# A graph-attention layer on one core: the leaky ReLU as u + c·max(u, 0) with pre-scaled weights, its linear part summed per head before the sort

## Chip, core and metric

One core of one Trainium2 chip runs the whole layer in one launch. The metric is the device time of the launch in microseconds. Three executions of the kernel before took 2129.59, 2129.82 and 2130.38 us; their median is 2129.82 us.

## What is computed

The reference, cut to what matters here (6,250 nodes, 100,000 edges, 128 features, 8 heads of 16; `h` is the layer-normed, rectified `x`):

```python
hidden = h[src] @ ni_w.T + ni_b + (h[dst] @ nj_w.T + nj_b) + (edge_features @ e_w.T + e_b)
hidden = jnp.where(hidden >= 0, hidden, 0.2 * hidden).reshape(E, 8, 16)
logits = jnp.einsum('ehd,hd->eh', hidden, attn_proj)
ex     = jnp.exp(logits - seg_max[src]);  scores = ex / denom[src]
msgs   = (concat([h[dst], edge_features]) @ msg_w.T + msg_b).reshape(E, 8, 16) * scores[..., None]
x      = x + segment_sum(msgs, src) @ out_w.T + out_b
```

Edges arrive sorted by `dst`; the softmax and the sum go by `src`.

## The kernel before

The kernel is a row of stages with a barrier between them.

**tables** normalises the nodes and projects them. What belongs to `src` stays in SBUF (`node_a`, three bf16 parts); what belongs to `dst` goes to a table in DRAM.

**buckets** counts edges per bucket of 128 source nodes and fixes where each bucket starts.

**edges** walks 196 groups of 512 edges. TensorE turns the edge features, multiplies them by `w_edge` (256 columns: hidden part and message part) and adds the `dst` rows with a one-hot product. ScalarE copies the result to a row buffer (`to_rows`, L872 to L875). VectorE makes one-hots, splits the window of the table into parts, and works out each edge's row in the sorted order (`find_place`, L973 to L994). GpSimd then scatters the rows with four indirect DMAs a group (L825). A row holds two halves, hidden and message, each of 128 values and 4 more, the first of which is the node's number: 264 floats. There are four row buffers (R = 4): `find_place` and `to_rows` wait until the scatter of four groups ago has landed.

**logits** walks the sorted rows in 224 groups of 512 edges with eight buffers (W = 8). SyncE loads the hidden half (two DMAs a group, L1037). GpSimd takes the node's number within its bucket (L1145, L1148). TensorE spreads it (L1089), ScalarE makes a one-hot of it in two steps (L1121, L1127). TensorE then sums, for each of the four tiles, three bf16 matmuls of the one-hot with `node_a` (L1107) and one f32 matmul of the identity with the loaded half row (L1110). ScalarE copies the sum out of PSUM (L1135), VectorE makes max(0.2 u, u) (L1175), GpSimd multiplies by the attention vector (L1155), VectorE sums over each head (L1181). The PSUM sums have four banks: `hidden` of a group waits for `leak` of the group four back.

**spread_of_logits**, **maxima** (skipped for these data), **sums** (exponential, weighting on GpSimd, one-hot matmul per node) and **output** follow; the change reaches them only by the distance between rows in DRAM.

The order of the work on every engine is written out by `staggered`: in slot u an engine runs each step for the group `lag` slots back, in the order of the list. For logits the lists are: TensorE spread at lag 0 and hidden at lag 2, ScalarE distance 0, one-hot 1, copy 3; GpSimd node_in_bucket 0, scale 5; VectorE leak 4, head_sums 6. Before the change every group takes its half row in on TensorE, since

```python
def on_tensor(u):
    return u >= 0
```

Of the kernel before, what the change touches and what calls it, by code (L numbers as in the profile page):

```python
# [41 lines left out]
SLOPE = 0.2  # L42


class Plan:


    def __init__(self, n_nodes, n_edges, dim, heads):
# [18 lines left out]
        self.HALF = dim + 4  # L67
# [33 lines left out]
def gnn_kernel(nc, x, src, dst, edge_attr, w_node, w_edge, w_out, ni_b, nj_b, e_b, msg_b, out_b,  # L101
# [5 lines left out]
    with ExitStack() as whole:  # L107
# [48 lines left out]
        t.attn = sb("attn", [P, D])  # L156
        t.out_bias = sb("out_bias", [P, D])
# [86 lines left out]
def tables(nc, pl, t):  # L244
    D, NT = pl.D, pl.NT
    META = pl.EG // 2
    with ExitStack() as ctx:
# [8 lines left out]
        bias_in = sb("bias_in", [P, 2, D])  # L256
        stats = sb("stats", [P, NT * 6])
# [21 lines left out]
        weights_loaded = sem("weights_loaded")  # L279
        bias_loaded = sem("bias_loaded")  # L280
# [21 lines left out]
        with nc.Block() as block:  # L302
# [84 lines left out]
            def _(pe):  # L387
# [10 lines left out]
                pe.wait_ge(weights_loaded, 16 * 5)  # L398
# [16 lines left out]
            def _(dve):  # L415
# [45 lines left out]
                chain.then(nc.vector.memset(bias[:, D:2 * D], 0.0))  # L461
                dve.wait_ge(std_ready, 1)
# [230 lines left out]
def edges(nc, pl, t):  # L693
# [8 lines left out]
    with ExitStack() as ctx:  # L702
# [32 lines left out]
        rows_ready, scattered, placed = map(sems, ("rows_ready", "scattered", "placed"))  # L735
# [29 lines left out]
        with nc.Block() as block:  # L765
# [32 lines left out]
            def _(pool):  # L798
# [20 lines left out]
                def scatter(after, u):  # L819
# [128 lines left out]
            def _(dve):  # L948
# [24 lines left out]
                def find_place(i, u):  # L973
# [19 lines left out]
                    v.tensor_copy(rows[:, u, D:J * pl.ROW:pl.ROW],  # L993
                                  t.id1[:, ds(col, J)]).then_inc(ids_ready[u], 1)  # L994

# [11 lines left out]
                def program(near):  # L1007
                    if near:
                        staggered(dve, N_IT, [(0, one_hot), (0, split_window), (0, split_rest),
                                              (1, find_place)])  # L1010
                    else:
                        staggered(dve, N_IT, [(1, find_place), (1, add_gathered)])
# [29 lines left out]
def logits(nc, pl, t):  # L1042
# [3 lines left out]
    with ExitStack() as ctx:  # L1046
# [3 lines left out]
        def sems(name):  # L1050
# [6 lines left out]
        hid = sb("hid", [P, W, J * D])  # L1057
        loaded, rel_ready, rel_spread, away_ready, one_t_ready = map(
            sems, ("half_loaded", "rel_ready", "rel_spread", "away_ready", "one_t_ready"))
        summed, evicted, leaky, scaled, logit_ready = map(  # L1060
            sems, ("hidden_summed", "hidden_evicted", "leaky_ready", "hidden_scaled",
# [6 lines left out]
        def on_tensor(u):  # L1068
            return u >= 0

        with nc.Block() as block:
            @block.sync
            def _(sp):
                rows_of = OfUnits(nc, sp, "row", t.unit_row, pl.E)

                def load(i, u):
                    starts = rows_of.of_group(i, u)
                    wait_used(sp, summed[u] if on_tensor(u) else evicted[u], i)
# [5 lines left out]
            def _(pe):  # L1084
# [29 lines left out]
                staggered(pe, N_IT, [(0, spread), (2, hidden)], W)  # L1114

            @block.scalar
            def _(act):
# [12 lines left out]
                def copy_hidden(i, u):  # L1130
                    if not on_tensor(u):
                        return
                    act.wait_ge(summed[u], i + 1)
                    wait_used(act, logit_ready[u], i)
                    nc.scalar.copy(hid[:, u, :], hid_ps[u]).then_inc(evicted[u], 1)  # L1135

                staggered(act, N_IT, [(0, distance), (1, one_hot), (3, copy_hidden)], W)

            @block.gpsimd
            def _(pool):  # L1140
                def node_in_bucket(i, u):
# [3 lines left out]
                    nc.gpsimd.tensor_tensor(rel_bf[:, u, :], half[:, u, D:J * H2:H2],  # L1145
                                            t.tile_base[:, ds(col, J)],
                                            ALU.subtract).then_inc(rel_ready[u], 1)
                    nc.gpsimd.tensor_tensor(t.rel[:, ds(col, J)], half[:, u, D:J * H2:H2],  # L1148
# [3 lines left out]
                def scale(i, u):  # L1152
                    pool.wait_ge(leaky[u], i + 1)
                    h = hid[:, u, :].rearrange("p (j d) -> p j d", j=J)
                    nc.gpsimd.tensor_tensor(h, h, under(t.attn[:, :], J), ALU.mult).then_inc(scaled[u], 1)  # L1155

                staggered(pool, N_IT, [(0, node_in_bucket), (5, scale)], W)

            @block.vector
            def _(dve):  # L1160
                v = nc.vector

                def add_half(i, u):
                    if on_tensor(u):
                        return
                    dve.wait_ge(summed[u], i + 1)
                    wait_used(dve, logit_ready[u], i)
                    v.tensor_tensor(hid[:, u, :].rearrange("p (j d) -> p j d", d=D),
                                    hid_ps[u].rearrange("p (j d) -> p j d", d=D),
                                    half[:, u, :].rearrange("p (j f) -> p j f", f=H2)[:, :, 0:D],  # L1170
                                    ALU.add).then_inc(evicted[u], 1)

                def leak(i, u):
                    dve.wait_ge(evicted[u], i + 1)
                    v.scalar_tensor_tensor(hid[:, u, :], hid_ps[u] if on_tensor(u) else hid[:, u, :],  # L1175
                                           SLOPE, hid[:, u, :],
                                           ALU.mult, ALU.max).then_inc(leaky[u], 1)

                def head_sums(i, u):
                    dve.wait_ge(scaled[u], i + 1)  # L1180
                    v.tensor_reduce(t.logits[:, ds((i * W + u) * J * H, J * H)],  # L1181
                                    hid[:, u, :].rearrange("p (k d) -> p k d", d=HD),
                                    AX.X, ALU.add).then_inc(logit_ready[u], 1)

                staggered(dve, N_IT, [(3, add_half), (4, leak), (6, head_sums)], W)
# [470 lines left out]
```

## Time and profile before

| | us |
|---|---|
| median of three runs | 2129.82 |
| the profiled execution | 2127.79 |
| its span, first to last instruction | 2125.9 |
| mean granted TensorE clock in it | 0.965 |
| stage tables and buckets (start to first scatter) | 221 |
| stage edges (first to last scatter) | 1024 |
| stage logits (first to last hidden matmul) | 485 |
| stage sums (first to last matmul) | 301 |

The stages follow one another, so each is read by itself: which engine has no idle time within it, and what the others wait for. A busy share over the whole span says little. Matmul durations overlap one another; how far apart their starts are tells TensorE's pace.

### The profile page before, as it was taken

What the parts mean: (1) busy time and instruction counts of PE and PEld (TensorE: products, weight loads), DVE (VectorE), ACT (ScalarE), POOL (GpSimd) and SP (SyncE); (2) the same over time, 40 slices, a digit from 0 to 9 for tenths busy, and PEclk for the clock granted to TensorE, in tenths of its full rate; (3) what the DMA queues carried; (4) which work ended last, traced back from release to release, by engine and by line L of the source; (5) the groups of instructions that cost most, each with busy time, mean ns of one, the idle gap of its engine ahead of it and who ended that gap; (6) DMA issues with size and microseconds to landing.
All of it is one profiled execution on the core that took longest, in us unless ns stands there. A gap on an engine that the chain in (4) does not pass through costs nothing. (4 is left out here: it accounts for less than half of the span.)

```text
span 2125.9 us, 55615 instructions
## 1 busy us (share of the span) xinstructions
PE 1701.6 (80%) x15239; PEld 1394.6 (66%) x15240; DVE 1288.7 (61%) x3224; ACT 900.2 (42%) x1552; POOL 1398.3 (66%) x1711
## 2 busy tenths in 40 slices
PE   0553988888888888888888839999999982888887
PEld 0221766666666666666666639999999972777776
DVE  2984655555555555555555505655555565888887
ACT  0110434433343333443333428888888861222222
POOL 0000677777777777777777747777777762777775
PEclk9986999999999999999999969999999996999999
DMA  3111555555555555555555435555555525777773
GB/s 95 64 59 22 181 178 177 182 176 184 177 178 179 183 177 178 178 177 180 179 182 178 155 104 128 126 125 125 125 124 126 125 74 153 197 194 196 193 194 102
DMA packets 358292, 320.56 MB, mean 151 GB/s; under 512 B 36058, under 2 KB 304668, under 8 KB 358258
## 3 DMA queue, kind: packets, MB, share of 16 engines
q1 hardware_dynamic: 258402, 184.34, 32.6%
q0 software_dynamic: 37632, 105.65, 13.5%
q10 hardware_dynamic: 62224, 30.16, 5.8%
q8 instruction: 15, 0.25, 0.1%
q14 instruction: 19, 0.16, 0.0%
HBM read 204.39 MB, written 116.00 MB: 151 GB/s over the span
## 5 line engine op out<-in xcount | busy, mean ns | idle before, releaser
L825 POOL DMA_INDIRECT sorted_rows<-rows,place x784 | 784.7, 1001 | 249.9 <-issue 184.6
L930 PE MATMUL psum<-w_edge,feat_t 128*128 128x256 f32 x1568 | 478.5, 387 | 0.0
L875 ACT COPY rows<-psum 128x1024 f32<-128x1024 f32 x196 | 198.5, 1013 | 573.0 <-DMA sorted_rows<-rows,place 358.4
L936 PE MATMUL psum<-windows,dst_hot_t 128*128 128x256 bf16 x2352 | 396.4, 276 | 0.0
L1110 PE MATMUL psum<-half,ident 128*128 128x128 f32 x1792 | 393.0, 301 | 0.0
L1155 POOL TENSOR_TENSOR hid<-hid,attn 128x512 f32<-128x512 f32 x224 | 285.6, 1275 | 131.8 <-DVE hid L1175 131.8
L1477 PE MATMUL psum<-wm,one_s 128*128 128x136 f32 x1792 | 267.0, 292 | 58.6 <-DVE one_s L1495 27.8
L936 PEld LDWEIGHTS psum<-windows,dst_hot_t 128*128 128x128 bf16 x2352 | 227.7, 97 | 128.9 <-issue 1.5
L1462 POOL TENSOR_TENSOR wm<-msg,wm 128x512 f32<-128x512 f32 x224 | 236.0, 1059 | 105.0 <-ACT wm L1440 59.7
L1175 DVE SCALAR_TENSOR_TENSOR hid<-psum,hid 128x512 f32<-128x512 f32 x224 | 154.9, 692 | 235.0 <-ACT hid L1135 235.0
L1477 PEld LDWEIGHTS psum<-wm,one_s 128*128 128x128 f32 x1792 | 223.6, 190 | 102.0 <-issue 98.6
L991 DVE TENSOR_TENSOR place<-place_f,pad_off 128x4 int32<-128x4 f32 x196 | 33.2, 169 | 396.4 <-DMA sorted_rows<-rows,place 395.9
L1110 PEld LDWEIGHTS psum<-half,ident 128*128 128x128 f32 x1792 | 271.2, 191 | 0.0
L1107 PE MATMUL psum<-nodes,one_t 128*128 x1792 | 255.3, 220 | 0.0
L930 PEld LDWEIGHTS psum<-w_edge,feat_t 128*128 128x128 f32 x1568 | 237.3, 189 | 10.9
L1121 ACT ACTIVATE away<-psum,less_p 128x512 bf16<-128x512 f32 x224 | 153.9, 687 | 119.7 <-PE psum L1089 119.7
L900 PE MATMUL psum<-ident_bf,dst_hot 128*128 128x128 bf16 x784 | 78.1, 222 | 156.8 <-DVE dst_hot L957 156.8
L1107 PE MATMUL psum<-node_a,one_t 128*128 x896 | 199.2, 222 | 2.2
L900 PEld LDWEIGHTS psum<-ident_bf,dst_hot 128*128 128x128 bf16 x784 | 45.6, 98 | 199.9 <-DVE dst_hot L957 199.5
L1440 ACT ACTIVATE wm<-shared,less_top 128x32 f32 (+1 forms) x224 | 71.9, 321 | 239.8 <-PE psum L1477 238.6
L1507 DVE TENSOR_TENSOR nodes<-nodes,psum 128x136 f32 x448 | 131.7, 294 | 52.2 <-PE psum L1477 13.8
L1127 ACT ACTIVATE one_t<-away,ones 128x512 bf16<-128x512 bf16 x224 | 159.4, 711 | 0.0
(166 smaller groups left out, 2629.1 us busy)
## 6 DMA issues: line engine op xcount, KB each, us to landing
half<-sorted_rows SPq DMA_DIRECT2D x448, 132.0 KB, 2.6
feat<-in_edge_attr SPq DMA_DIRECT2D x195, 256.0 KB, 3.2
msg<-sorted_rows ACTq DMA_DIRECT2D x224, 128.0 KB, 3.3
msg<-sorted_rows SPq DMA_DIRECT2D x224, 128.0 KB, 3.3
windows<-dst_table SPq DMA_DIRECT2D x196, 128.0 KB, 2.2
sorted_rows<-rows,place POOLq DMA_INDIRECT x784
dst_table<-bm_out SPq DMA_DIRECT2D x50, 128.0 KB, 1.7
out<-node_a SPq DMA_DIRECT2D x12, 256.0 KB
```

The costliest lines, as they stand in the source:

```text
L825: nc.gpsimd.indirect_dma_start(out=t.rows[:, :], out_offset=bass.IndirectOffsetOnAxis(ap=place[:, u, j:j + 1], axis=0), in_=rows[:, u, j * ...
L875: nc.scalar.copy(rows_view(u), prod_view(u)).then_inc(rows_ready[u], 1)
L930: last = nc.tensor.matmul(to, feat_t[:, u % 2, j * P:(j + 1) * P], t.w_edge[:, :], start=True, stop=not near)
L936: last = nc.tensor.matmul(to, dst_hot_t[:, u % 2, j * P:(j + 1) * P], part, start=False, stop=k == 2)
L1107: last = nc.tensor.matmul(to, one_t[:, u, j * P:(j + 1) * P], part, start=k == 0, stop=k == 2 and not on_tensor(u))
L1110: last = nc.tensor.matmul(to, t.ident[:, :], half[:, u, j * H2:j * H2 + D], start=False, stop=True)
L1121: nc.scalar.activation(away[:, u % 2, :], rel_ps[u], ACT.Abs, bias=t.less_p[:, :]).then_inc(away_ready[u], 1)
L1127: nc.scalar.activation(one_t[:, u, :], away[:, u % 2, :], ACT.Relu, bias=t.ones[:, 0:1], scale=-1.0).then_inc(one_t_ready[u], 1)
L1155: nc.gpsimd.tensor_tensor(h, h, under(t.attn[:, :], J), ALU.mult).then_inc(scaled[u], 1)
L1175: v.scalar_tensor_tensor(hid[:, u, :], hid_ps[u] if on_tensor(u) else hid[:, u, :], SLOPE, hid[:, u, :], ALU.mult, ALU.max).then_inc(leaky ...
L1462: nc.gpsimd.tensor_tensor(tiles[:, :, 0:D].rearrange("p j (h d) -> p j h d", d=HD), msg[:, u, :].rearrange("p (j h d) -> p j h d", j=J, d=HD),
L1477: last = nc.tensor.matmul(sum_ps[u][:, (j // K) * WM:(j // K + 1) * WM], one[:, u, j * P:(j + 1) * P], wm[:, u % 4, j * WM:(j + 1) * WM], ...
```

## The change

The leaky ReLU times the attention vector a is rewritten. With s = min(0.2 a, a), the value a·leaky(v) equals u + c·max(u, 0), where u = s·v, and c is 4 for positive a and -0.8 for negative a (`bend`). The scale s is multiplied once into the weights and biases of the hidden part. The sum over a head then splits in two: the sum of u over the head, which is linear, and the sum of c·max(u, 0).

```diff
+RISE = 1.0 / SLOPE - 1.0
+FALL = 1.0 - SLOPE
-        self.HALF = dim + 4
+        self.LIN = dim
+        self.ID = dim + heads
+        self.HALF = dim + heads + 4
...
+                dve.wait_ge(weights_loaded, 16 * 5)
+                chain.then(nc.vector.scalar_tensor_tensor(slope[:, :], t.attn[:, :], SLOPE, t.attn[:, :],
+                                                          ALU.mult, ALU.min))
+                nc.vector.tensor_tensor(bias[:, 0:D], bias[:, 0:D], slope[:, :], ALU.mult)
...
+                nc.vector.tensor_copy(fall[:, 0:1], t.bend[:, 0:1]).then_inc(weights_scaled, 1)
...
-                pe.wait_ge(weights_loaded, 16 * 5)
+                pe.wait_ge(weights_scaled, 1)
```

In **edges** the linear part of the edge (its own and its `dst` node's) is summed per head by VectorE into 8 new floats of the row, ahead of the next group's row numbers; the scatter waits for it. A row has 280 floats instead of 264.

```diff
+                    pool.wait_ge(line_ready[u], after)
                     for j in range(J):
                         nc.gpsimd.indirect_dma_start(
...
+                def line(i, u):
+                    dve.wait_ge(rows_ready[u], i + 1)
+                    tiles = rows[:, u, :].rearrange("p (j f) -> p j f", f=pl.ROW)
+                    v.tensor_reduce(tiles[:, :, pl.LIN:pl.LIN + pl.H],
+                                    tiles[:, :, 0:D].rearrange("p j (h d) -> p j h d", d=pl.HD),
+                                    AX.X, ALU.add).then_inc(line_ready[u], 1)
...
                         staggered(dve, N_IT, [(0, one_hot), (0, split_window), (0, split_rest),
-                                              (1, find_place)])
+                                              (2, line), (1, find_place)])
```

The order list of VectorE in edges, one slot in the steady part, before (L957 is the one-hot, L964 and L969 the two splits, L978 to L993 `find_place`):

```order
L957 TENSOR_TENSOR dst_hot<-dst_rel,lane_bf 128x512
L964 TENSOR_TENSOR windows<-windows 128x256
L969 TENSOR_TENSOR windows<-windows 128x256
L978 TENSOR_TENSOR rank<-psum,next_row 128x200
L982 TENSOR_TENSOR next_row<-next_row,psum 128x50
L984 TENSOR_TENSOR rank<-rank,shared 128x200
L987 TENSOR_REDUCE place_f<-rank 128x4
L991 TENSOR_TENSOR place<-place_f,pad_off 128x4
L993 COPY rows<-id 128x4
```

and the same slot in the changed kernel:

```order
L982 TENSOR_TENSOR dst_hot<-dst_rel,lane_bf 128x512
L989 TENSOR_TENSOR windows<-windows 128x256
L994 TENSOR_TENSOR windows<-windows 128x256
L1024 TENSOR_REDUCE rows<-rows 128x4x8
L1003 TENSOR_TENSOR rank<-psum,next_row 128x200
L1007 TENSOR_TENSOR next_row<-next_row,psum 128x50
L1009 TENSOR_TENSOR rank<-rank,shared 128x200
L1012 TENSOR_REDUCE place_f<-rank 128x4
L1016 TENSOR_TENSOR place<-place_f,pad_off 128x4
L1018 COPY rows<-id 128x4
```

One reduce per group is new, between the splits of group g and the row numbers of group g-1; it belongs to group g-2.

In **logits** ScalarE's copy and GpSimd's multiplication are gone. VectorE reads u from PSUM and writes c·max(u, 0), sums it per head, and adds the linear part, which GpSimd has copied out of the loaded row; the row buffer is free once TensorE (or VectorE) and GpSimd have read it. In every fourth group TensorE leaves the half row out, and VectorE adds it into PSUM instead.

```diff
         def on_tensor(u):
-            return u >= 0
+            return u % 4 != 3
...
-                    wait_used(sp, summed[u] if on_tensor(u) else evicted[u], i)
+                    wait_used(sp, summed[u] if on_tensor(u) else half_added[u], i)
+                    wait_used(sp, line_kept[u], i)
...
-                    wait_back(pe, leaky if on_tensor(u) else evicted, i, u, 4)
+                    wait_back(pe, bent_ready, i, u, 4)
...
-                staggered(pe, N_IT, [(0, spread), (2, hidden)], W)
+                staggered(pe, N_IT, [(0, spread), (3, hidden)], W)
...
-                staggered(act, N_IT, [(0, distance), (1, one_hot), (3, copy_hidden)], W)
+                staggered(act, N_IT, [(0, distance), (1, one_hot)], W)
...
+                def keep_line(i, u):
+                    nc.gpsimd.tensor_copy(
+                        t.logits[:, ds((i * W + u) * J * H, J * H)].rearrange("p (j h) -> p j h", j=J),
+                        half[:, u, :].rearrange("p (j f) -> p j f", f=H2)[:, :, pl.LIN:pl.LIN + H]
+                        ).then_inc(line_kept[u], 1)
...
-                staggered(pool, N_IT, [(0, node_in_bucket), (5, scale)], W)
+                staggered(pool, N_IT, [(0, node_in_bucket), (0, keep_line)], W)
...
+                    v.tensor_tensor(tiles, tiles,
+                                    half[:, u, :].rearrange("p (j f) -> p j f", f=H2)[:, :, 0:D],
+                                    ALU.add).then_inc(half_added[u], 1)
+
+                def bend(i, u):
+                    dve.wait_ge(summed[u] if on_tensor(u) else half_added[u], i + 1)
+                    wait_used(dve, bends_ready[u], i)
+                    v.scalar_tensor_tensor(bent[:, u, :].rearrange("p (j d) -> p j d", d=D),
+                                           hid_ps[u].rearrange("p (j d) -> p j d", d=D),
+                                           0.0, under(t.bend[:, :], J), ALU.max,
+                                           ALU.mult).then_inc(bent_ready[u], 1)
...
-                staggered(dve, N_IT, [(3, add_half), (4, leak), (6, head_sums)], W)
+                staggered(dve, N_IT, [(4, add_half), (5, bend), (6, head_bends), (7, add_line)], W)
```

TensorE's rows in logits, one group before (L1089 is the spread, L1107 the one-hot matmuls, L1110 the half row; the rows between matmuls are register work of its sequencer):

```order
L1089 MATMUL psum<-ident_bf,rel_bf 128x128 x4
L1028 ISA
L1107 MATMUL psum<-node_a,one_t 128x128
L1107 REGISTER_ALU
L1107 MATMUL psum<-nodes,one_t 128x128
L1107 ISA
L1107 MATMUL psum<-nodes,one_t 128x128
L1110 MATMUL psum<-half,ident 128x128
L1107 MATMUL psum<-node_a,one_t 128x128
L1107 MATMUL psum<-nodes,one_t 128x128 x2
L1110 MATMUL psum<-half,ident 128x128
```

and the fourth group of the changed kernel (L1123 the spread, L1141 the one-hot matmuls):

```order
L1123 MATMUL psum<-ident_bf,rel_bf 128x128 x4
L1060 ISA
L1141 MATMUL psum<-node_a,one_t 128x128
L1141 REGISTER_ALU
L1141 MATMUL psum<-nodes,one_t 128x128
L1141 ISA
L1141 MATMUL psum<-nodes,one_t 128x128
L1141 MATMUL psum<-node_a,one_t 128x128
L1141 MATMUL psum<-nodes,one_t 128x128 x2
```

In that group the four f32 matmuls (one after every third bf16 matmul) are gone; the other three groups keep them. VectorE's rows of a fourth group in the changed kernel (L1196 adds the half row, L1203 bends, L1211 sums per head, L1218 adds the linear part; before, a slot was L1175 and L1181 alone):

```order
L1196 TENSOR_TENSOR psum<-psum,half 128x512
L1203 SCALAR_TENSOR_TENSOR bent<-psum,attn 128x512
L1211 TENSOR_REDUCE bends<-bent 128x32
L1218 TENSOR_TENSOR shared<-shared,bends 128x32
```

The last row, of 32 values a partition, stands in every slot, the first in one of four.

## Rows read from the trace of the kernel before

**Rows 1.** The profiled run by stretches: engine busy, clock, DMA share
```profile
core 0: us, PE busy (x) PEld busy (x) DVE busy (x) ACT busy (x) POOL busy (x), PEclk, DMA share, GB/s
...
221.00:1245.00 1024.00, 846.57 (x7575) 658.29 (x7573) 557.30 (x1745) 402.44 (x582) 784.66 (x784) 0.99 0.54 177
...
1261.00:1746.00 485.00, 482.82 (x5361) 449.23 (x5360) 284.98 (x444) 394.28 (x668) 350.62 (x665) 1.00 0.51 123
1746.00:1792.00 46.00, 1.04 (x4) 0.69 (x4) 27.04 (x21) 3.22 (x7) 3.33 (x4) 0.55 0.42 113
```
**Rows 2.** Groups by line: busy and mean ns | idle before, releaser
```profile
L825 POOL DMA_INDIRECT sorted_rows<-rows,place x784 | 784.7, 1001 | 249.9 <-issue 184.6 <-ACT rows L875 50.3 <-DVE rows L993 14.6
```
**Rows 3.** Waits, whole run: who for whom, us in total, times, longest
```profile
DVE place L991 <- DMA sorted_rows<-rows,place: 395.9, 188, 3.8
...
POOL sorted_rows L825 <- DVE rows L993: 14.6, 48, 0.3
```
**Rows 4.** Timeline of edges, GpSimd and others around one group
```profile
704.47 1.01 ACT L875 COPY rows<-psum 128x1024 f32<-128x1024 f32 x1 [2.64 <-PE psum L936]
...
704.49 0.19 DVE L991 TENSOR_TENSOR place<-place_f,pad_off 128x4 int32<-128x4 f32 x1 [1.72 <-DMA sorted_rows<-rows,place]
...
705.16 0.33 SPq L772 DMA_DIRECT2D windows<-dst_table  x1
...
706.03 0.34 SPq L778 DMA_DIRECT2D feat<-in_edge_attr  x1
...
710.25 0.69 DVE L957 TENSOR_TENSOR dst_hot<-dst_rel,lane_bf 128x512 bf16<-128x512 bf16 x1
...
710.91 1.22 POOL L825 DMA_INDIRECT sorted_rows<-rows,place  x1 [0.30 <-issue]
712.44 0.98 POOL L825 DMA_INDIRECT sorted_rows<-rows,place  x1 [0.30 <-issue]
```
**Rows 5.** Groups by line in logits, 1300 to 1600 us
```profile
L1110 PE MATMUL psum<-half,ident 128*128 128x128 f32 x1110 | 242.4, 300 | 0.0
...
L1127 ACT ACTIVATE one_t<-away,ones 128x512 bf16<-128x512 bf16 x140 | 99.6, 711 | 0.0
L1175 DVE SCALAR_TENSOR_TENSOR hid<-psum,hid 128x512 f32<-128x512 f32 x139 | 96.1, 692 | 122.4 <-ACT hid L1135 122.4
L1121 ACT ACTIVATE away<-psum,less_p 128x512 bf16<-128x512 f32 x139 | 95.5, 687 | 54.0 <-PE psum L1089 54.0
L1181 DVE TENSOR_REDUCE shared<-hid 128x512 f32 x139 | 93.9, 676 | 0.0
```
**Rows 6.** Timeline of TensorE in logits: starts of spreads and matmuls
```profile
1735.40 0.39 PE L1089 MATMUL psum<-ident_bf,rel_bf 128*128 128x128 bf16 x4
...
1736.07 0.22 PE L1107 MATMUL psum<-node_a,one_t 128*128 x1
...
1736.24 0.44 PE L1110 MATMUL psum<-half,ident 128*128 128x128 f32 x2
1736.51 0.22 PE L1107 MATMUL psum<-node_a,one_t 128*128 x1
...
1737.41 0.39 PE L1089 MATMUL psum<-ident_bf,rel_bf 128*128 128x128 bf16 x4
...
1739.72 0.39 PE L1089 MATMUL psum<-ident_bf,rel_bf 128*128 128x128 bf16 x4
```
**Rows 7.** L1037's DMA issues, their landing, what SyncE's queue waited for
```profile
L1037 SPq DMA_DIRECT2D half<-sorted_rows x448: 542/543/981, 1252.5 to 1729.8; - x150
...
L1037 SPq DMA_DIRECT2D msg<-sorted_rows x224: 560/566/1363, 1782.9 to 2079.0; - x112
...
DMA to landing us min/median/max: 2.4/2.8/11.9
...
SPq L1037 <- PE psum L1110: 77.4, 184, 0.5
```
**Rows 8.** Groups by line, whole run: nearest to the new small steps
```profile
L982 DVE TENSOR_TENSOR next_row<-next_row,psum 128x50 f32<-128x50 f32 x196 | 40.7, 207 | 6.8
...
L1617 DVE TENSOR_TENSOR node_a<-node_a,psum 128x512 f32<-128x512 f32 (+1 forms) x13 | 8.6, 667 | 4.8 <-PE psum L1576 4.6
...
L459 DVE TENSOR_TENSOR bias<-bias,bias_in 128x128 f32<-128x128 f32 x1 | 0.3, 293 | 0.0
```

More of the change, by code:

```diff
@@ L156, in gnn_kernel @@
         t.attn = sb("attn", [P, D])
+        t.bend = t.attn
         t.out_bias = sb("out_bias", [P, D])
@@ L256, in tables @@
         bias_in = sb("bias_in", [P, 2, D])
+        slope = sb("slope", [P, D])
+        fall = sb("fall", [P, D])
         stats = sb("stats", [P, NT * 6])
@@ L461, in _ @@
                 chain.then(nc.vector.memset(bias[:, D:2 * D], 0.0))
+                dve.wait_ge(weights_loaded, 16 * 5)
+                chain.then(nc.vector.scalar_tensor_tensor(slope[:, :], t.attn[:, :], SLOPE, t.attn[:, :],
+                                                          ALU.mult, ALU.min))
+                nc.vector.tensor_tensor(bias[:, 0:D], bias[:, 0:D], slope[:, :], ALU.mult)
+                nc.vector.tensor_tensor(t.w_edge[:, 0:D], t.w_edge[:, 0:D], slope[:, :], ALU.mult)
+                nc.vector.tensor_scalar(fall[:, :], t.attn[:, :], 0.0, FALL, ALU.is_lt, ALU.mult)
+                chain.then(nc.vector.tensor_tensor(
+                    w_node[:, 0:2 * D].rearrange("p (k d) -> p k d", k=2),
+                    w_node[:, 0:2 * D].rearrange("p (k d) -> p k d", k=2),
+                    under(slope[:, :], 2), ALU.mult))
+                chain.then(nc.vector.tensor_scalar(t.bend[:, :], t.attn[:, :], 0.0, RISE, ALU.is_gt, ALU.mult))
+                chain.then(nc.vector.tensor_tensor(t.bend[:, :], t.bend[:, :], fall[:, :],
+                                                   ALU.subtract))
+                nc.vector.tensor_copy(fall[:, 0:1], t.bend[:, 0:1]).then_inc(weights_scaled, 1)
                 dve.wait_ge(std_ready, 1)
@@ L1144, in node_in_bucket @@
                     wait_used(pool, rel_spread[u], i)
[L1145 removed]
+                    nc.gpsimd.tensor_tensor(rel_bf[:, u, :], half[:, u, pl.ID:J * H2:H2],
                                             t.tile_base[:, ds(col, J)],
                                             ALU.subtract).then_inc(rel_ready[u], 1)
[L1148 removed]
+                    nc.gpsimd.tensor_tensor(t.rel[:, ds(col, J)], half[:, u, pl.ID:J * H2:H2],
                                             t.tile_base[:, ds(col, J)],
                                             ALU.subtract)
[L1152 to L1155, printed above, removed]
[L1157 removed]
+                def keep_line(i, u):
[4 more added lines that the diff above has]
+                staggered(pool, N_IT, [(0, node_in_bucket), (0, keep_line)], W)
             @block.vector
@@ L1166, in add_half @@
                     dve.wait_ge(summed[u], i + 1)
-                    wait_used(dve, logit_ready[u], i)
[L1168 to L1177, printed above, removed]
@@ new lines, in head_bends, with add_line @@
+                def head_bends(i, u):
+                    dve.wait_ge(bent_ready[u], i + 1)
+                    wait_used(dve, logit_ready[u], i)
+                    v.tensor_reduce(bends[:, u, :], bent[:, u, :].rearrange("p (k d) -> p k d", d=HD),
+                                    AX.X, ALU.add).then_inc(bends_ready[u], 1)
+                def add_line(i, u):
+                    dve.wait_ge(bends_ready[u], i + 1)
+                    dve.wait_ge(line_kept[u], i + 1)
+                    at = ds((i * W + u) * J * H, J * H)
+                    v.tensor_tensor(t.logits[:, at], t.logits[:, at], bends[:, u, :],
+                                    ALU.add).then_inc(logit_ready[u], 1)
```

27 lines of the change are left out of this document (10 added, 17 removed).

## The prediction

> **What bounds the kernel now.** I read the run by stretches first, to see which stage the edits fall in and which engine is full there. In logits TensorE is busy for 482.8 of 485 us, VectorE for 285, ScalarE for 394, GpSimd for 351 [rows 1]: logits ends when TensorE does. In edges GpSimd has 784 scatters of 1.001 us; its idle time before them, 249.9 us over 784, is 0.32 us each [rows 2], and where a view names a releaser other than "issue" the gap is the same (14.6 us in 48 times, [rows 3]; 0.30 behind each in [rows 4]). So GpSimd never really waits: 4 x (0.98 + 0.30) = 5.1 us, plus some longer ones, make 1024 / 196 = 5.22 us a group.
>
> Then the timeline of TensorE in logits for its pace. Spreads start at 1735.40, 1737.41 and 1739.72: groups take 2.01 and 2.31 us in turn (the longer loads bucket numbers), mean 2.16 [rows 6]. 1110 f32 matmul records in 300 us, eight a group, say the same: 2.16 [rows 5]. Within a tile, 0.44 us from one L1107 to the next (1736.07 to 1736.51), the f32 part starts after 0.17 us, so the half row costs 0.27 us a tile.
>
> Last SyncE's queue in logits. Its DMA issues take 0.543 us, two a group; it waits for TensorE 77.4 us in all, from 1252.5 to 1729.8 [rows 7]. So its own work is (477.3 - 77.4) / 223 = 1.79 us a group. It is the second bound, and close.
>
> **The change part by part.**
>
> *Logits, TensorE.* Three groups of four stay; the fourth loses 4 x 0.27 = 1.08 us. A four costs 2 x 2.31 + 2.01 + (2.01 - 1.08) = 7.56 us, or 1.89 a group. Bounds: 1.89 if register work hides behind the shorter run of matmuls, 2.16 if nothing is gained.
>
> *Logits, SyncE.* It gets one more wait a group (`line_kept`). No row prices it; from 0 (hidden) to 0.1 us. I take 0.06: 1.85 us. The half row grows from 528 to 560 bytes, but issue doesn't go by bytes: rows of 528 bytes took 0.543, of 512 bytes 0.566 [rows 7].
>
> *Logits, VectorE.* The bend is a step like L1175 (0.692), the head sum like L1181 (0.676) [rows 5]. Adding the line, 128x32, lies just under L982's 128x50 (0.207): 0.20. Adding the half row is like L1617 (0.667), in one of four: 0.17 [rows 8]. Sum 1.74 us by durations, less by starts, under 1.89. The order gives each step its input one slot early, and bend of g-4, which `hidden` of g waits for, runs two slots ahead of it.
>
> *Logits, the others.* ScalarE keeps 0.687 + 0.711 = 1.40 [rows 5]; its copy and GpSimd's multiplication were beside TensorE and give nothing by going. GpSimd gets a copy of 32 values where it had a multiplication of 512. The buffer loop is 8 x 1.9 = 15 us; issue 1.4, landing 2.8 [rows 7], spread and three slots 7, hidden 1.8 and the fourth group's 0.7 on VectorE make about 14, so it closes, without much left.
>
> TensorE at 1.89 and SyncE at 1.85 in a closed loop do not give exactly 1.89; I take 1.93. Gain: 224 x (2.16 - 1.93) = **-51.5 us**. The hidden matmuls start one slot later: **+1.9**. After TensorE's last group VectorE has half row, bend, two sums and the line to finish: **+1.0**.
>
> *Tables.* VectorE gets eight small ops ahead of the first normalised tile. Three hang on each other at about 0.29 (L459, 0.293, [rows 8]), the others overlap: **+2.1**. Bounds 1 and 4.
>
> *Edges, VectorE.* The new reduce has the input size of L1181: 0.68 us. VectorE waits 395.9 us in 188 groups, 2.1 us each, for a landing before it writes row numbers [rows 3]. The reduce goes ahead of that wait and is eaten by it: 0; if the cover were gone, 196 x 0.68 = 133 us.
>
> *Edges, the scatter's new wait.* At 704.49 VectorE is released by the landing of group g-4 [rows 4]. Between g-4 and g GpSimd has three groups, 15.6 us of scatters. ScalarE has the rows 1.0 us after the release; the line is ready after one-hot, two splits and reduce, some 2.8 us after. GpSimd reaches g some 12 us after. So the wait is met in the steady part. Only the first group pays: **+1.0**.
>
> *Edges, the scatter itself.* Rows grow from 1056 to 1120 bytes, 6.06%. No row shows an indirect DMA of another size. Bounds: 0, and the whole step in proportion, 784 x 1.285 x 0.0606 = +61 us. A gain is excluded, since the count stays. I take 0: the nearest pair, SyncE's issues of 128 and 256 KB with 128 pieces each, take 0.33 and 0.34 [rows 4]. Against me stands that those come from another kind of queue. The Trainium skill ("Perfetto Trace Analysis", section "DMA Instruction — SWDGE (GPSIMD)") says that such an instruction's profiled time is the making of descriptors and not the moving of data; by that rule the term is 0 as well, and by plain proportion the sum would be 61 us worse.
>
> *Edges, collisions.* The scatter at 710.91, which starts while VectorE's bf16 one-hot L957 still runs, took 1.22 us, its neighbour 0.98 [rows 4]. Over 784 the mean is 1.001, so 16 us are lost this way; the new reduce doesn't move L957, which still follows the landing. Bounds 0 and as much again: ±16. The Trainium skill ("SBUF — State Buffer", "Who interferes with whom") holds that a tensor_tensor leaves descriptor making alone and a reduce never contends. The trace contradicts its first half. If the reduce stalled scatters as L957 does, the sum would be up to 16 us worse.
>
> *The rest.* Loads of messages keep 512 bytes. TensorE's clock is at 0.55 of full between logits and sums [rows 1]; where it rises again may move by some us: ±7.
>
> Sum: -51.5 + 1.9 + 1.0 + 2.1 + 1.0 = -45.5. The profiled execution took 2127.79 us (span 2125.9), 2.0 below the median of 2129.82. So 2082.3 in its terms, **2084 us** against the median.
>
> **The rivals.**
>
> *SyncE or VectorE becomes the bound of logits.* The added wait costs more than 0.06, or VectorE's four steps don't overlap (1.74 plus their waits). For it: the second bound is within 4% of the first, and the buffer loop has about 1 us left. Against: VectorE's steps now start 0.6 us apart. At 2.01 us a group: 224 x 0.08 = 18 us more, 2102; up to 2112. Chance 0.20.
>
> *The scatter goes by bytes, and the kernel is slower.* Place: L825, which edges is made of. Price: 78 ns a step at full proportion, +61 us: 2145. It decides from 45.5 / 784 = 58 ns a scatter on. For it: every ns on L825 is paid 784 times, with nothing to hide it. Against: the issue rows above. Chance 0.05.
>
> *The change doesn't relieve TensorE.* Register work between the matmuls fills the fourth group, and the pace stays 2.16. Then only the additions are left: 2136. Chance 0.03. In this case ScalarE's and GpSimd's lost work would show as idle time and nothing else.
>
> *The line is on the path of the scatter*, because GpSimd doesn't run as far behind as I read: at least the reduce in every group, +133 us, 2217. Chance 0.01.
>
> *TensorE runs at its bare 1.89, and phases of clock and collisions turn out well*: 2066 or so. Chance 0.04.
>
> **How the numbers follow.** My forecast has 0.67 and by itself reaches from 2072 to 2096 (a pace of 1.89 to 1.97, tables ±2, half of the collision term). With the first rival the range is **2070 to 2110**, which leaves out the slow cases and the edges of the fast ones. About 0.2%, 4 us, is what a measurement of this kernel can tell from no change. Faster takes in the forecast, the first and the last rival: 0.90 (0.67 + 0.20 + 0.04, less the partial byte price); within 0.2%: 0.03, where the scatter pays about 6% on its busy time alone; slower: 0.07.
>
> **What would show it.** Scatter mean near 1.00 us and stage edges near 1024 us, or the third term is wrong; above 1.06 the slower rival has come true. In logits 224 groups at 1.89 to 1.97 us, TensorE still without idle time, SyncE's wait for TensorE near 20 us instead of 77. VectorE busy 1.7 to 1.75 us a group, its wait for landings in edges down from 2.1 to about 1.4 us. If TensorE shows idle time before the spread, SyncE or the loop of eight buffers has taken over. If the fourth group takes more than 1.1 us on TensorE, register work fills it. Logits shorter than 420 us or longer than 455 us would make the forecast wrong.

## The result, and the profile after

The changed kernel took 2066.40 us (median of four runs, 2064.96 to 2067.23), the kernel before on the same chip 2129.95 us (four runs, 2129.59 to 2130.38). The ratio is 0.9701, 95% interval 0.9684 to 0.9718: 63.5 us less, where 45.5 were forecast, and below the range of 2070 to 2110.

The profiled execution took 2066.94 us, span 2065.2, so 60.7 us less span than before. The page of the changed kernel, span and busy times:

```profile
span 2065.2 us, 55791 instructions
...
PE 1626.5 (79%) x14791; PEld 1333.1 (65%) x14792; DVE 1448.0 (70%) x3708; ACT 793.2 (38%) x1328; POOL 1155.8 (56%) x1711
```

The stretches of edges and logits, and the gap before sums (columns as in [rows 1]):

```profile
222.00:1245.00 1023.00, 847.90 (x7583) 659.96 (x7580) 671.90 (x1945) 403.55 (x584) 782.85 (x782) 0.99 0.56 183
1261.00:1683.00 422.00, 407.94 (x4912) 386.61 (x4913) 326.72 (x717) 289.88 (x448) 110.46 (x669) 0.99 0.63 151
1683.00:1730.00 47.00, 1.85 (x17) 1.28 (x16) 28.86 (x28) 2.73 (x6) 0.51 (x1) 0.54 0.41 108
```

Edges is as long as in [rows 1]. Logits is 422 us instead of 485, and TensorE is no longer full in it (407.94 of 422). The granted clock, the column after the busy times, is nearly the same in both kernels: 0.99 against 1.00 in logits and 0.54 against 0.55 in the gap. So the clock does not explain the gain. The spread matmuls of each kernel in logits (before, then after; minimum, median and maximum in ns, first and last start):

```profile
L1089 PE MATMUL psum<-ident_bf,rel_bf x896: 219/219/314, 1256.4 to 1739.9; 128*128 128x128 bf16 x180
```
```profile
L1123 PE MATMUL psum<-ident_bf,rel_bf x896: 216/220/315, 1259.9 to 1677.4; 128*128 128x128 bf16 x180
```

From the first group's spread to the last group's it is 483.3 and 417.3 us over 223 intervals: 2.167 and 1.872 us a group. With the other marks, the whole difference in us, each entry rounded by itself:

| between | before | after | difference |
|---|---|---|---|
| start to first spread of logits | 1256.4 | 1259.9 | +3.5 |
| first to last spread | 483.3 | 417.3 | -66.0 |
| last spread to first sums matmul | 52.2 | 53.4 | +1.2 |
| sums | 301.0 | 301.1 | +0.2 |
| last sums matmul to the end | 33.1 | 33.4 | +0.3 |
| span | 2125.9 | 2065.2 | -60.7 |

The waits of the changed kernel (who for whom, us in all, times, longest), against [rows 3]:

```profile
POOL rel_bf L1172 <- DMA half<-sorted_rows: 318.0, 224, 11.8
...
DVE place L1016 <- DMA sorted_rows<-rows,place: 289.9, 186, 2.9
...
ACT away L1155 <- PE psum L1123: 153.9, 169, 29.8
```

The first row had this counterpart in the kernel before:

```profile
POOL rel_bf L1145 <- DMA half<-sorted_rows: 18.3, 6, 11.6
```

In each of the 224 groups of logits GpSimd now waits for the load to land. SyncE's queue hardly waits for TensorE any more: where [rows 7] has 77.4 us, the changed kernel has

```profile
SPq L1069 <- PE psum L1144: 0.7, 1, 0.7
```

So the loop of eight buffers does not hold the loads back either. SyncE's queue in 30 us of logits, with its small register work between the issues left out:

```profile
1495.97 28.76 SPq L1069 DMA_DIRECT2D half<-sorted_rows  x32
```

32 issues are 16 groups. Over the stage (first and last start, duration min/median/max):

```profile
L1069 SPq DMA_DIRECT2D half<-sorted_rows x448: 542/543/1302, 1255.9 to 1673.7; - x150
```

417.8 us over 223 is 1.87 us a group, the same as the pace of the spreads. So the first reading was: **SyncE's issue sets the pace of logits at 1.87**. That left a question. The prediction has three groups of four at TensorE's 2.2 on average; how can the whole be at 1.87 and TensorE idle?

### The profile page after: what moved, and what is told of

Read it like the earlier page. It is cut to its first block and busy times, and to the rows that moved or that the text cites. A ratio compares the mean times of both kernels' runs of the same rounds, so it can differ in the third digit from the quotient of the medians.

```text
span 2065.2 us, 55791 instructions
## 1 busy us (share of the span) xinstructions
PE 1626.5 (79%) x14791; PEld 1333.1 (65%) x14792; DVE 1448.0 (70%) x3708; ACT 793.2 (38%) x1328; POOL 1155.8 (56%) x1711
## 5 line engine op out<-in xcount | busy, mean ns | idle before, releaser
L850 POOL DMA_INDIRECT sorted_rows<-rows,place x784 | 785.1, 1001 | 250.2 <-issue 166.8
L1144 PE MATMUL psum<-half,ident 128*128 128x128 f32 x1344 | 295.5, 302 | 0.0
L1016 DVE TENSOR_TENSOR place<-place_f,pad_off 128x4 int32<-128x4 f32 x196 | 32.2, 164 | 291.1 <-DMA sorted_rows<-rows,place 289.9
L1141 PE MATMUL psum<-nodes,one_t 128*128 x1792 | 234.3, 219 | 0.0
L1172 POOL TENSOR_TENSOR rel_bf<-half,tile_base 128x4 bf16<-128x4 f32 x224 | 44.4, 198 | 318.0 <-DMA half<-sorted_rows 318.0
L1144 PEld LDWEIGHTS psum<-half,ident 128*128 128x128 f32 x1344 | 203.7, 192 | 0.0
L1141 PE MATMUL psum<-node_a,one_t 128*128 x896 | 190.7, 222 | 11.6 <-issue 10.3
L1203 DVE SCALAR_TENSOR_TENSOR bent<-psum,attn 128x512 f32<-128x512 f32 x224 | 153.0, 683 | 43.4 <-PE psum L1144 42.7
L925 PEld LDWEIGHTS psum<-ident_bf,dst_hot 128*128 128x128 bf16 x784 | 45.5, 98 | 201.8 <-DVE dst_hot L982 201.5
```

Of the source, the lines that this page charges most:

```text
L850: nc.gpsimd.indirect_dma_start(out=t.rows[:, :], out_offset=bass.IndirectOffsetOnAxis(ap=place[:, u, j:j + 1], axis=0), in_=rows[:, u, j * ...
L1141: last = nc.tensor.matmul(to, one_t[:, u, j * P:(j + 1) * P], part, start=k == 0, stop=k == 2 and not on_tensor(u))
L1144: last = nc.tensor.matmul(to, t.ident[:, :], half[:, u, j * H2:j * H2 + D], start=False, stop=True)
L1203: v.scalar_tensor_tensor(bent[:, u, :].rearrange("p (j d) -> p j d", d=D), hid_ps[u].rearrange("p (j d) -> p j d", d=D), 0.0, under(t.bend ...
```

## The experiments

Ratios are against the kernel before, run on the same chip as the variant. On the three chips of the experiments it took 2125.7 to 2126.7 us (medians), 3 to 4 us less than beside the result, so ratios are to be compared and not microseconds. "Period" is the mean distance from one group's spread to the next, from the first group to the last. "Pattern" is the same by place in a round of four groups, without the first and last 16 groups.

### The lag alone, in the kernel before (before_lag3)

```diff
-                staggered(pe, N_IT, [(0, spread), (2, hidden)], W)
+                staggered(pe, N_IT, [(0, spread), (3, hidden)], W)
```

and the consumers one slot later (copy 4, scale 6, VectorE 4, 5, 7).

> The kernel before, with the hidden matmuls of logits one slot later (lag 3 instead of 2), and every step behind them one slot later too; all arithmetic as before. Theory L (before, TensorE's sequencer stood waiting for ScalarE's one-hot and so did its register load in the open; one slot more lets the load run ahead): groups of 2.01 us each instead of 2.01 and 2.31 in turn, so logits shorter by about 224 x 0.15 = 33 us and a time near 2097. Theory Q (the whole gain of the change is the fourth group's missing f32 matmuls, and the load's 0.30 us is work): 2129 to 2132.

Measured: 2094.59 us (2093.89 to 2095.51), ratio 0.9852 [0.9835, 0.9868]. The lag gives 31 us by itself. All groups take 2.01 us; the 2.31 is gone. TensorE's spread here:

```profile
L1089 PE MATMUL psum<-ident_bf,rel_bf x896: 219/219/314, 1254.4 to 1704.8; 128*128 128x128 bf16 x180
```

What was the 0.30? Every second group TensorE's sequencer loads four bucket numbers into registers (`of_group`). That load in the kernel before, over the run and then within 1402 to 1405 us (last: first and last start):

```profile
L1026 PEldq TENSOR_LOAD <-unit_bucket x112: 327/332/354, 1259.8 to 1741.5; - x112
...
L1026 PEldq TENSOR_LOAD <-unit_bucket x1: 330/330/330, 1404.2 to 1404.2; - x1
```

and around it, in the timeline of the same stretch:

```profile
1402.28 0.39 PE L1089 MATMUL psum<-ident_bf,rel_bf 128*128 128x128 bf16 x4
...
1403.29 0.71 ACT L1127 ACTIVATE one_t<-away,ones 128x512 bf16<-128x512 bf16 x1
...
1404.30 0.39 PE L1089 MATMUL psum<-ident_bf,rel_bf 128*128 128x128 bf16 x4
...
1404.69 0.10 PEld L1107 LDWEIGHTS psum<-node_a,one_t 128*128 128x128 bf16 x1 [0.18 <-issue]
```

The one-hot that the next group needs ends at 1404.00. The sequencer has stood at its wait for it until then, so the load begins only at 1404.2, and the first matmul starts 0.39 us after the spread instead of 0.22 (0.17 late); the next two matmuls, with register operations between them, are together another 0.12 late. With lag 3 the same load stands at 1502.6, in the middle of the matmuls of the group before:

```profile
L1026 PEldq TENSOR_LOAD <-unit_bucket x1: 330/330/330, 1502.6 to 1502.6; - x1
```
```profile
1501.64 0.39 PE L1089 MATMUL psum<-ident_bf,rel_bf 128*128 128x128 bf16 x4
1501.86 0.22 PE L1107 MATMUL psum<-node_a,one_t 128*128 x1
...
1502.65 0.71 ACT L1127 ACTIVATE one_t<-away,ones 128x512 bf16<-128x512 bf16 x1
...
1503.65 0.39 PE L1089 MATMUL psum<-ident_bf,rel_bf 128*128 128x128 bf16 x4
```

Here the one-hot that runs from 1502.65 to 1503.36 is needed a slot later than the spread at 1503.65; the wait is met when the sequencer comes to it. So 0.30 us in every other group were an exposed register load with the register operations behind it: 112 x 0.30 = 34 us by this account, and the stretch of the spreads is 33 us shorter (450.2 us instead of 483.3).

The busy time of [rows 1], 482.82 of 485 us, could not show this. The four matmuls of the spread at 1404.30 are drawn as busy until 1404.69, exactly where the late matmul begins.

### The changed kernel with the old lag (after_lag2)

```diff
-                staggered(pe, N_IT, [(0, spread), (3, hidden)], W)
+                staggered(pe, N_IT, [(0, spread), (2, hidden)], W)
...
-                staggered(dve, N_IT, [(4, add_half), (5, bend), (6, head_bends), (7, add_line)], W)
+                staggered(dve, N_IT, [(3, add_half), (4, bend), (5, head_bends), (6, add_line)], W)
```

> The changed kernel with the hidden matmuls back at lag 2 and VectorE's four steps one slot earlier. Theory L: the one-hot is late again for every group, and worst behind the short fourth group, so logits grows by at least 33 us, perhaps 45, and the time is 2100 to 2112. Rival (SyncE's queue alone sets the pace of the changed kernel, the lag is indifferent): 2064 to 2069.

Measured: 2127.07 us (2125.23 to 2128.39), ratio 1.0005 [0.9996, 1.0015]. A miss: part of the gain was expected to be left, and none is. The period is 2.166, the pattern 2.32, 0.91, 3.41, 2.01. The short group is as short as hoped, and the next gives it back whole: 0.91 + 3.41 = 4.32, the same as 2.01 + 2.31 before. Timeline of that place:

```profile
1502.40 0.39 PE L1123 MATMUL psum<-ident_bf,rel_bf 128*128 128x128 bf16 x4
...
1503.31 0.38 PE L1123 MATMUL psum<-ident_bf,rel_bf 128*128 128x128 bf16 x4
...
1504.81 0.23 PE L1141 MATMUL psum<-node_a,one_t 128*128 x1 [1.11 <-ACT one_t L1161]
```

TensorE is at the next group 1.1 us sooner and finds no one-hot, for ScalarE's two steps (0.69 and 0.71 us) started only behind the spread of 1502.40, at 1502.82, and ended at 1504.12. The register load follows, the first matmul starts at 1504.81, and with 1.91 us of hidden matmuls the spread after it starts at 1506.72: 4.32 us for two groups. At lag 2 this loop of spread, distance, one-hot, register load and hidden sets the pace, and work taken off TensorE within it buys a wait.

### The rewrite alone (after_rewrite_only)

Lag 2 as above, and every half row on TensorE.

```diff
         def on_tensor(u):
-            return u % 4 != 3
+            return u >= 0
```

> The changed kernel with hidden back at lag 2 and every half row on TensorE: what is left of the change is the rewritten arithmetic, without ScalarE's copy and GpSimd's multiplication. Theory L: TensorE keeps 2.16 us a group, since its late one-hot and its exposed register load are as in the kernel before; the time is 0 to 5 us above before. Rival C (the missing copy makes ScalarE's one-hot come earlier, and the load runs ahead by that): up to 30 us below before.

Measured: 2126.72 us (2124.92 to 2127.86), ratio 1.0000 [0.999, 1.0009]; pattern 2.32, 2.01, 2.31, 2.01, as before. The rewriting of the leaky ReLU takes work from ScalarE and GpSimd, adds a reduce in edges and 64 bytes to a row, and nets nothing at this lag; the next run shows the same at lag 3.

### The changed kernel with every half row on TensorE (after_all_tensor)

The same one-line edit, with lag 3 kept.

> The changed kernel with every half row added on TensorE, none on VectorE. Theory L: TensorE sets the pace again at 2.01 us a group instead of 1.87, so logits is longer by 224 x 0.14 = 31 us and the time is near 2098. Theory Q (lag worth nothing, load still exposed): 2.16 a group, 65 us longer, near 2131.

Measured: 2094.79 us (2094.53 to 2095.1), ratio 0.9853 [0.9837, 0.987], all groups at 2.01: the result of before_lag3 over again. The four runs make a table of two by two:

| | half rows all on TensorE | one in four on VectorE |
|---|---|---|
| lag 2 | 1.0000 | 1.0005 |
| lag 3 | 0.9853 | 0.9704 (after_again, below) |

One in four on VectorE is worth nothing at lag 2 and 0.0149 (32 us) at lag 3.

### Half of the loads on another queue (after_split_load, after_split_ahead)

If SyncE's issue is the bound at 1.87, giving one of the two issues of a group to ScalarE must lower the pace; if TensorE is, it must not. First:

```diff
-                    load_units(t, sp, starts, range(Q), u, half, 0, H2, loaded)
+                    load_units(t, sp, starts, range(0, Q, 2), u, half, 0, H2, loaded)
...
+                def load(i, u):
+                    starts = rows_of.of_group(i, u)
+                    wait_used(act, summed[u] if on_tensor(u) else half_added[u], i)
+                    wait_used(act, line_kept[u], i)
+                    load_units(t, act, starts, range(1, Q, 2), u, half, 0, H2, loaded)
...
-                staggered(act, N_IT, [(0, distance), (1, one_hot)], W)
+                staggered(act, N_IT, [(0, load), (0, distance), (1, one_hot)], W)
```

> The changed kernel with one of the two half-row DMAs of a group issued on ScalarE's queue instead of SyncE's. Theory S (SyncE's issue of 1.87 us a group is now the bound of logits): TensorE's own pace shows, about (3 x 2.01 + 0.96)/4 = 1.75 plus some exposed load, 1.75 to 1.82 us a group, so 11 to 27 us less, 2040 to 2055. Rival (TensorE with its exposed register load is the bound at 1.87): 2063 to 2069. Against both, ScalarE waits in order for its loads, which could delay one-hots: then slower than 2069.

Measured: 2568.52 us, ratio 1.2085 [1.2065, 1.2105], a period of 4.127. The experiment was built wrong: ScalarE issues the load of a group and goes straight on to `distance` of the same group, which needs the data, so all landings stand in ScalarE's path. Its timeline and the wait behind it:

```profile
1504.10 0.69 ACT L1163 ACTIVATE away<-psum,less_p 128x512 bf16<-128x512 f32 x1 [3.11 <-PE psum L1123]
1504.51 0.55 ACTq L1069 DMA_DIRECT2D half<-sorted_rows  x1
```
```profile
POOL rel_bf L1180 <- DMA half<-sorted_rows: 821.5, 224, 11.4
```

This run says nothing about the bound of the changed kernel. So once more, with the load three slots ahead of its use:

```diff
-                staggered(act, N_IT, [(0, load), (0, distance), (1, one_hot)], W)
+                staggered(act, N_IT, [(0, load), (3, distance), (4, one_hot)], W)
```

> As the run with the split loads (half of SyncE's half-row DMAs on ScalarE's queue), but ScalarE's two one-hot steps stand three slots behind its load, so that the load is issued ahead of the work that depends on it. That run took 4.13 us a group, since ScalarE's load of a group stood right before the step that needs it. Theory S (SyncE's 1.87 us issue is the bound of the changed kernel): 1.75 to 1.82 us a group, 2036 to 2051 against a changed kernel near 2062 on this chip. Rival (TensorE with its register load is the bound): no change within 3 us.

Measured: 2033.39 us (2032.34 to 2035.09), ratio 0.9563 [0.9547, 0.9579]; period 1.736, pattern 2.01, 2.01, 0.91, 2.01, a little faster than expected. SyncE's issue was the bound: bytes, buffers and all arithmetic are as in the changed kernel, and only the place of one issue and ScalarE's order differ. With one issue a group SyncE waits again:

```profile
SPq L1069 <- PE psum L1144: 97.5, 109, 3.2
...
SPq L1069 <- DVE psum L1204: 42.9, 54, 0.8
```

and (2.01 + 2.01 + 0.91 + 2.01) / 4 = 1.735 is TensorE's own pace: 2.01 is its group in before_lag3, and 0.91 the group without the half row.

### One half row in two on VectorE (after_half_vector, after_split_half)

```diff
         def on_tensor(u):
-            return u % 4 != 3
+            return u % 2 == 0
```

> The changed kernel with every second half row added on VectorE instead of every fourth. Theory S: TensorE falls to about (2.01 + 0.96)/2 = 1.5 us a group, but SyncE still issues a group in 1.87, so no gain: within 3 us of the changed kernel. Rival T (TensorE is the bound of the changed kernel): up to 0.2 us a group, 45 us less. Rival V (VectorE, 1.51 us by starts and 0.15 more, is the bound): some us slower.

Measured: 2063.57 us (2063.2 to 2063.88), ratio 0.9705 [0.9689, 0.9721], period 1.867. A second short group gives nothing while SyncE issues both loads, which tells the same from the other side. With the split load of after_split_ahead as well:

> The changed kernel with the split loads three slots ahead, and every second half row on VectorE. With SyncE and ScalarE sharing the issues TensorE paces at 1.74 us a group with one half row in four on VectorE. With two in four TensorE's own pace is near 1.5, and VectorE's is 0.60 + 0.60 + 0.11 + 0.30 = 1.61 by starts: VectorE becomes the bound at 1.61 to 1.70, 9 to 28 us less than the run with split loads alone. If ScalarE's one-hot steps behind TensorE's short groups are late, 1.74 or more, and no gain.

Measured: **2000.93 us** (1998.82 to 2001.8), ratio 0.9408 [0.9392, 0.9423]; period 1.595, some us better than expected. This is the best version, 126 us under the kernel before on its chip. 300 us within its logits (columns as in [rows 1]) and VectorE's groups of rows in them:

```profile
1300.00:1600.00 300.00, 299.63 (x3788) 278.33 (x3785) 300.00 (x662) 245.42 (x379) 93.91 (x567) 1.00 0.68 181
```
```profile
L1211 DVE SCALAR_TENSOR_TENSOR bent<-psum,attn 128x512 f32<-128x512 f32 x189 | 147.9, 783 | 0.0
...
L1204 DVE TENSOR_TENSOR psum<-psum,half 128x512 f32<-128x512 f32 x95 | 75.4, 793 | 0.0
L1226 DVE TENSOR_TENSOR shared<-shared,bends 128x32 f32 x189 | 53.4, 282 | 0.0
```

VectorE is never idle. TensorE's busy time is full as well, but its pattern (0.91, 2.26, 0.94, 2.27) has 0.25 us more in every second group than its own 2.01, so TensorE is not at its own pace. VectorE is the likely next bound; no run takes work off it to show that.

### The reduce behind the row numbers (after_line_last)

```diff
-                                              (2, line), (1, find_place)])
+                                              (1, find_place), (2, line)])
```

> The changed kernel with VectorE's line step in edges behind the row numbers of the group before instead of ahead of them; the line then stands behind a wait for a landing. If GpSimd runs some 12 us behind its sequencer, as I read it: no change within 3 us. If the line is near the path of the scatter, each group waits up to the 1.4 us of VectorE's landing wait and edges grows by 50 us or more.

Measured: 2082.18 us (2081.28 to 2085.4), ratio 0.9795 [0.9779, 0.9812]: 19 us slower than the changed kernel, between the two expectations and by neither of their reasons. Edges takes 1043.8 us from its first scatter to its last, 20.9 more, with scatters of the same median:

```profile
L850 POOL DMA_INDIRECT sorted_rows<-rows,place x784: 972/973/1506, 221.1 to 1264.9; - x196
```

The mean is 1028 ns here and 1001 in the changed kernel, and 784 x 27 ns = 21 us is the whole loss. The gap between scatters stays 0.30, so nobody waits; single scatters are longer. Which ones, the timeline shows:

```profile
804.74 0.68 DVE L1024 TENSOR_REDUCE rows<-rows 128x32 f32<-128x512 f32 x1
805.34 0.68 DVE L982 TENSOR_TENSOR dst_hot<-dst_rel,lane_bf 128x512 bf16<-128x512 bf16 x1
805.41 1.45 POOL L850 DMA_INDIRECT sorted_rows<-rows,place  x1 [0.30 <-issue]
...
807.17 0.97 POOL L850 DMA_INDIRECT sorted_rows<-rows,place  x1 [0.30 <-issue]
```

The row numbers follow a landing, and landings are in step with GpSimd. Put between them and the one-hot L982, the reduce shifts the one-hot by 0.6 us, onto the start of the next scatter. Over all 784 scatters 142 start while L982 runs, with a mean of 1225 ns; in the changed kernel 94, with 1145; in the kernel before 98, with 1136. Against the median of 973 that is 36 us lost instead of 16, which is nearly all of the 21. Scatters that start while the reduce runs alone have 973 (94 of them in the changed kernel, 51 here). So the reduce by itself does no harm, and where it stands does, by what it moves. That the one-hot is the cause is read from these coincidences in time; no run changes the one-hot itself.

### The longer row alone (before_wide_rows)

```diff
-        self.HALF = dim + 4
+        self.HALF = dim + 12
```

in the kernel before, for rows of 280 floats.

> The kernel before with 280 floats a row instead of 264 (8 unused floats in each half), all else as before. The scatter's median was 981 ns at 264 and 973 ns in the changed kernel at 280. If row size does it, the median here is 973 and the stage up to 6 us shorter; if the new step does, it stays 981. By bytes (my rival on record) it would be 1041 and 47 us more. The loads of logits grow by 6% too: no effect expected, within 3 us.

Measured: 2131.11 us (2129.26 to 2133.87), ratio 1.0023 [1.0013, 1.0033], some 5 us. The scatter of 1120-byte rows, in the kernel before:

```profile
L825 POOL DMA_INDIRECT sorted_rows<-rows,place x784: 979/980/1534, 219.2 to 1246.6; - x196
```

980 ns, against 981 at 1056 bytes. Its mean is 1007 instead of 1001, and 784 x 6 ns = 5 us. These 5 us lie in the scatters that start while the one-hot L957 runs: 97 with a mean of 1196 ns, where the kernel before has 98 with 1136; all others have a mean of 981 in both. So bytes do not price a scatter that stands alone, and the pace of logits stays 2.166.

### The changed kernel once more (after_again)

> The changed kernel once more, as the reference for the variants on the chip of this call: ratio to before 0.970 as the first time, with scatters of 1.00 us mean and 1.87 us a group in logits.

Measured: 2062.83 us (2062.66 to 2064.29), ratio 0.9704 [0.9688, 0.972], period 1.870. The ratio holds on another chip.

## Why the prediction was wrong by 18 us

Sign and place were right: the gain is in logits, and nearly all else stayed put. That the forecast came within 18 us is in part luck. It put the whole gain on the half row in every fourth group, which is worth 32 us at lag 3 and nothing at lag 2; another 31 us come from the lag, which it booked as a cost. By its own steps:

- **"Groups take 2.01 and 2.31 us in turn (the longer loads bucket numbers), mean 2.16."** The reading was right and its meaning missed. This is the step that failed. I took 2.31 as TensorE's work and let it stand in the changed kernel ("2 x 2.31 + 2.01 + ..."). 0.30 of it was a register load that stood in the open, because at lag 2 the one-hot came just in time; at lag 3 every such group takes 2.01. The lag 2 to 3 was costed as **+1.9** for the late start and nothing else; alone it measures -31 us (before_lag3).
- **TensorE, "1.89 a group".** TensorE's own pace in the changed kernel is 1.74 (after_split_ahead), below the lower bound that the prediction gave this term. "The fourth loses 1.08 us" is confirmed: 2.01 - 1.08 = 0.93 expected, 0.91 measured.
- **SyncE, "1.85", with 0.06 for the new wait.** Measured 1.87. It was called the second bound; it is the first, because TensorE needs only 1.74. The sum took **1.93** for two nearly equal paces of 1.89 and 1.85. With 1.74 and 1.87 logits simply runs at the slower. In numbers: 223 x (2.167 - 1.872) = 66 us instead of 51.5, which is 14 us of the miss of 18.
- **VectorE, "1.74".** Its parts measure 0.683, 0.675, 0.183 and 0.700 / 4, in all 1.72 by durations: right, and hidden. Its busy time is less, 326.72 / 224 = 1.46 us a group, since the steps overlap; the sign "busy 1.7 to 1.75" was wrong.
- **Start of hidden +1.9, end of VectorE +1.0, tables +2.1, edges +1.0.** Together +6.0 were forecast. The table above has +3.5 up to the first spread and +1.2 after the last. The first scatter starts at 224.0 instead of 221.3 us in the profiled runs. Over all profiles it starts at 219.0 to 221.3 in the three kernels with the old tables and at 220.3 to 224.0 in the ten with the new, 2 us later in the mean, for tables and first group together.
- **Edges, the reduce: 0.** Right: 1022.3 us before, 1022.9 after. VectorE's wait for landings fell from 2.1 to 289.9 / 186 = 1.56 us (1.4 forecast).
- **Edges, the scatter: 0.** Right: mean 1001 ns in both, and at most 5 us for the bytes when taken alone.
- **Collisions 0 ± 16.** Right for this order of steps: 98 scatters start during the one-hot before, 94 after. after_line_last shows that the bound was about the right size: one other order costs 19.
- **The chip.** The profiled executions differ by 60.9 us, the medians by 63.5; some 3 us of the miss are how far single executions lie from their medians.

Of the rivals, the first named what happened, SyncE as the bound, but priced it at 2.01 us a group, slower than the forecast, because it sat on a TensorE at 1.89. The buffer loop with "about 1 us left", which it leaned on too, did not bind: SyncE waited for TensorE 0.7 us in all. The last rival, "2066 or so", had the number for another reason (TensorE at 1.89 and luck in other stages) and a chance of 0.04; that it came near is luck. The timelines that I read could have told: the first one-hot matmul starts 0.17 us late behind a spread in every second group, with "issue" as the releaser. Subtracting 2.01 from 2.31 and asking which 0.30 us they were would have led to the load and to the wait in front of it.

What stays open: the median scatter is 981 ns in the kernel before (980 with wide rows) and 973 in the versions of the changed kernel (976 in after_lag2), while in the changed kernel more scatters are over 1030 ns (145 against 81 of 784), so the means agree. Most of the added long ones, 49, are among the 96 that start while the first split L989 runs (mean 1028); before, the 92 that start during that step (L964) have 981 and none is over 1030 (6 of 98 in before_lag3). Row size alone does neither: before_wide_rows has 980, and one long scatter of 92 at that step. The cause was not tried.

## What to carry to other kernels

A pace that alternates is two different things added up: subtract the short period from the long one and find the instructions in the difference before you scale it. Here a register load cost nothing where the wait in front of it in program order had already been met, and with its register operations 0.30 us where that wait ended just in time; a lag of one more slot bought that slack. Taking work off the fullest engine paid only once its feeding chain had slack (nothing at lag 2, 32 us at lag 3), and only down to the next bound, here a queue whose DMA issues have to be counted like busy time.

## What the runs showed of the hardware that was not expected

- A register load on TensorE's sequencer took 0.332 us (median of 112) and was exposed in every second group; hiding it gave 1.5% of the kernel (before_lag3).
- A queue that issues DMAs back to back can be the bound. SyncE's 1.87 us a group are 2 x 0.543 us of issue, 0.15 us for a register load of 0.299 in every second group, and for the rest, 0.63 us, short register operations and semaphore checks with the gaps between them. No engine row of the page shows it busy, because issues are not counted.
- The median time of an indirect DMA on GpSimd did not follow the bytes of a row: 981 ns at 1056, 980 at 1120. It did depend on what ran on VectorE at its start: during the bf16 one-hot the mean was 1136 to 1225 ns, during the bf16 split L994 1123 (48 scatters of after_line_last), during the f32 reduce alone 973. The Trainium skill ("SBUF — State Buffer", "Who interferes with whom") says that a reduce never contends, and these runs agree. It also has a tensor_tensor leave descriptor making alone, a point whose reason it calls inferred; the one-hot is a tensor_tensor, and these runs differ, as the prediction noted from one scatter.
- VectorE's bend of 128x512 values had a mean of 683 ns in the changed kernel and 783 in after_split_half, where VectorE is never idle. There the means add up to 0.783 + 0.777 + 0.793 / 2 + 0.282 = 2.24 us a group at a period of 1.595: durations that overlap cannot be added up to a cost.
